# A mixture-of-experts layer on one core: routed experts in jobs of 320 or 256 rows instead of tiles of 128

## The chip, the core and the metric

The kernel runs on one NeuronCore of a Trainium2 chip. TensorE (PE) multiplies: it holds a 128x128 operand that a weight load puts there (PEld in the profile) and streams the columns of the other past it into PSUM, which has eight banks of 512 float32 columns. VectorE (DVE), ScalarE (ACT) and GpSimd (POOL) work on SBUF, DVE and ACT also on PSUM; SyncE (SP) starts most transfers. Each engine takes its instructions in order; semaphores tie them together. The metric is device time in microseconds (us), lower is better.

## The reference, cut to what matters

The program is one block: cross attention, self attention, then this feed-forward part on 1024 tokens (B = 8 sequences of 128) with D = 512, F = 1024 and 8 experts, each token sent to its two best ones. The change is in the routed part.

```python
probs = softmax(xt @ Wg)                       # (1024, 8)
topv, topi = top_k(probs, 2); topv = topv / topv.sum(-1)
cw = zeros((T, E)).at[arange(T)[:, None], topi].set(topv)
h = gelu(einsum('td,edf->tef', xt, Wu))
y = einsum('tef,efd->ted', h, Wd)
moe = einsum('ted,te->td', y, cw)
out = x + gelu(xt @ W1) @ W2 + moe             # shared + routed
```

## The kernel before

**Numbers.** Each product of near float32 precision is three products of a rounded type (float32r): ACT rounds an operand to its high part (a Copy to hu, hd, rowT_h, gT_h), a subtraction gives the rest (lu, ld, rowT_l, gT_l), and PE adds high x high, rest x high and high x rest in one PSUM bank.

**Routing.** Logits, the two best experts and the place of each row are found on DVE (`Routing`). POOL scatters each token's normalized row, with its token number, its two weights and its first expert behind it, into `rows_scratch` in DRAM, where each expert has a region of 8 blocks of 128 rows. All blocks are zeroed during cross attention by SP (L277, 66 transfers). DVE counts rows and makes tables: how many tiles each expert has (`first_i`, L2153) and where each tile's block lies (`where_i`, L2164).

**Tiles.** The shared expert runs on the eight sequences (0 to 5 inside self attention, 6 and 7 at the start of `experts`), then the routed tiles follow, expert by expert, at least two an expert. PE's `tile` (L1979) takes a tile of 128 rows: 24 up products of 512 columns, the rows stationary and the weights streaming (L1988, L1992, L2000), with the result in `up_ps`; eight 128-column transposes of gelu's result (L1976), four of the next tile's rows (L1949); 24 down products of 512 columns (L2012, L2016, L2020). ACT does gelu from PSUM to SBUF (L2060), rounds the transposed result (L2063) and the next rows (L2046), loads the rows after that (L2042). DVE makes the rests (L2124, L2098), picks each row's weight (L2113 to L2118) and scales the result (L2192); POOL adds it to the output by an indirect transfer (L1916).

**Weights.** Two sets of buffers: hu0, hd0, lu0, ld0 (the shared expert, then every second routed one, from the second on) and hu1, hd1, lu1, ld1 (the first, third, ...). SP loads raw weights in eight chunks (L1876) as their buffers come free; ACT rounds them two experts ahead (L2054), POOL makes the rests (L1909); for the first routed expert DVE does (L2170). The first routed expert is known from the start, so its loads are SP's first step in `experts` (L1883). Waits are written by hand; no planner orders anything.

Of the kernel before, what the change touches and what calls it, by code (L numbers as in the profile page):

```python
# [12 lines left out]
P = 128  # L13
# [11 lines left out]
MAX_TILES = B * T // P + 2 * B * T // P + 2 * E  # L25
REGION = B * T // P
ROWS = E * REGION + 2
DC = D // P
# [1756 lines left out]
def experts(nc, room, stage, on, up_ap, down_ap, out_ap, rows_dram, x2, xn3, logits, hu0, hd0, lu0, ld0,  # L1785
# [7 lines left out]
    with ExitStack() as ctx:  # L1793
# [9 lines left out]
        hu = [hu0, sb("hu1", [P, DC, F], F32R)]  # L1803
        hd = [hd0, sb("hd1", [P, FC, D], F32R)]
        lu = [lu0, sb("lu1", [P, DC, F], F32R)]
        ld = [ld0, sb("ld1", [P, FC, D], F32R)]
# [3 lines left out]
        row = bo  # L1810
        y, g = room[:, 1, :], room[:, 2:4, :]
        chosen = sb("chosen", [P, 3])
        hold = sb("hold3", [P, MAX_TILES + 1])
        target = sb("target", [P, 1], U32)
        tag = sb("tag", [P, MAX_TILES + 2, 4])
        thr = sb("thr", [P, NT - 1])
        full = sb("full", [P, E, NT - 1])
        n_tiles = sb("n_tiles", [P, E])
        first = sb("first", [P, E + 1])
        first_i = sb("first_i", [P, E + 1], U32)  # L1820
        SEEN = MAX_TILES + 2
        gap = sb("gap", [P, E - 1])
        number, where = room[:, 0, D - 2 * SEEN:D - SEEN], room[:, 0, D - SEEN:D]
        where_i = sb("where_i", [P, SEEN], U32)
        passed = room[:, 0, 0:SEEN * (E - 1)].rearrange("p (t e) -> p t e", e=E - 1)
        iota = routing.iota

# [4 lines left out]
        rank_ps = ctx.enter_context(nc.psum_tensor("rank_ps", [P, E], F32))  # L1832
        total_ps = ctx.enter_context(nc.psum_tensor("total_ps", [P, 512], F32))
# [4 lines left out]
        firsts_done = sem("firsts_done")  # L1838
        where_done = sem("where_done")
# [13 lines left out]
        out_stored = sem("out_stored")  # L1853

        block = ctx.enter_context(nc.Block())

        def raw_part(i, flat=True):
# [6 lines left out]
        def bounds(eng, e):  # L1864

            lo = eng.value_load(first_i[0:1, bass.ds(e, 1)], min_val=NT, max_val=MAX_TILES - 2)
            hi = eng.value_load(first_i[0:1, bass.ds(e + 1, 1)], min_val=NT + 2, max_val=MAX_TILES)
            return lo, hi

        @block.sync  # L1870
        def _(sp):
            def load_raw(s):

                for i in range(CH):
                    sp.wait_ge(lo_done, CH * (s - 1) + i + 1)
                    sp.dma_start(raw_part(i, False), weight_source(up_ap[s], down_ap[s], i)) \  # L1876
                        .then_inc(raw_in[i], 16)
# [5 lines left out]
            load_raw(1)  # L1883
            for t in range(EARLY):
                store_out(t)
            sp.wait_ge(added, 16 * 2 * NT)
            sp.dma_start(row[:, :], rows_dram[0]).then_inc(row_in, 16)
            load_raw(2)
            for t in range(EARLY, NT):
                store_out(t)  # L1890
            for s in range(3, E + 1):
                load_raw(s)
# [3 lines left out]
        def _(pool):  # L1896
            pool.memset(hold[:, :], 0.0).then_inc(consts, 1)
            pool.iota(thr[:, :], pattern=[[P, NT - 1]], base=P, channel_multiplier=0,
                      allow_small_or_imprecise_dtypes=True).then_inc(consts, 1)
            pool.wait_ge(consts, 2)  # L1900
            pool.memset(thr[:, 0:1], -1.0).then_inc(consts, 1)
            pool.iota(number, pattern=[[1, SEEN]], base=0, channel_multiplier=0,
                      allow_small_or_imprecise_dtypes=True).then_inc(consts, 1)

            def weights_rest(s, chunks):

                for i in chunks:
                    pool.wait_ge(hi_done, s * CH + (i + 1))
                    nc.gpsimd.tensor_tensor(weight_chunk(lu[s % 2], ld[s % 2], i), raw_part(i),  # L1909
                                            weight_chunk(hu[s % 2], hd[s % 2], i), ALU.subtract).then_inc(lo_done, 1)  # L1910

            def add_rows(t):

                pool.wait_ge(y_copied, t + (AHEAD + 1))
                nc.gpsimd.tensor_tensor(hold[:, bass.ds(t, 1)], hold[:, 0:1], hold[:, 0:1], ALU.add)
                pool.indirect_dma_start(  # L1916
                    out=out_ap.rearrange("b t d -> (b t) d"),
                    out_offset=bass.IndirectOffsetOnAxis(
                        ap=target[:, :], axis=0),
                    in_=y[:, :], in_offset=None, bounds_check=B * T - 1, oob_is_err=False,  # L1920
                    compute_op=ALU.add).then_inc(added, 16)

            pool.wait_ge(consts, 4)
            for s in range(NT - 2, NT):
                routing.scatter(pool, s)
            pool.wait_ge(firsts_done, 1)
            pool.wait_ge(out_stored, 16 * NT)
            for e in range(E):
                lo, hi = bounds(pool, e)
                if e + 2 <= E:  # L1930
                    weights_rest(e + 2, range(DC))
                add_rows(lo)
                if e + 2 <= E:
                    weights_rest(e + 2, range(DC, CH))
                with pool.Fori(lo + 1, hi) as t:
                    add_rows(t)
            end = pool.value_load(first_i[0:1, E:E + 1], min_val=NT, max_val=MAX_TILES)  # L1937
            pool.wait_ge(row_in, end * 16 + 32)
            pool.wait_ge(added, end * 16 + NT * 16)
# [3 lines left out]
        def _(pe):  # L1943
            def turn(n, source):

                pe.wait_ge(rowTh_done, n + AHEAD)
                pe.wait_ge(rowTl_done, n + AHEAD)
                for c in range(DC):
                    mm = nc.tensor.transpose(rowT_ps[:, c, :], source[:, c * P:(c + 1) * P], ident[:, :])  # L1949
                mm.then_inc(rowT_done, 1)  # L1950

            def turn_next(t):

                if isinstance(t, int) and t + 1 < NT:
                    turn(t + 1, xn3[:, t + 1, :])
                else:
                    pe.wait_ge(row_in, t * 16 + 32)
                    turn(t + 1, row)

            def rank_last():  # L1960
# [3 lines left out]
                nc.tensor.matmul(rank_ps[:, :], before[:, :], routing.both[:, NT - 1, :], start=True, stop=False)  # L1964
                nc.tensor.matmul(rank_ps[:, :], ones[:, :], routing.heap[:, NT - 1, :], start=False, stop=True) \  # L1965
                    .then_inc(counted, 1)
                nc.tensor.matmul(total_ps[:, 0:E], ones[:, :], routing.both[:, NT - 1, :], start=True, stop=False)  # L1967
                nc.tensor.matmul(total_ps[:, 0:E], ones[:, :], routing.heap[:, NT - 1, :], start=False, stop=True) \  # L1968
# [10 lines left out]
            def tile(t, par, chunks, between=None):  # L1979

                wu, wd, ru, rd = hu[par], hd[par], lu[par], ld[par]
                pe.wait_ge(hi_done, chunks + DC)
# [287 lines left out]
```

## Time and profile before

| | us |
|---|---|
| median of 3 runs | 1538.42 (1536.82 to 1538.68) |
| the profiled execution | 1536.5 |
| its span | 1534.6 |
| cross and self attention, with most of the shared expert | to 1231.7 |
| last two shared tiles | 1231.7 to 1261.4 |
| routed tiles | 1261.4 to 1526.0 |
| last scatter | 1526.0 to 1534.6 |

The page gives each engine's busy time; the views give stretches, groups of instructions and the instructions in order. A matmul's duration is the latency of one; as they are pipelined, its price in a row of them is the distance between starts.

### The profile page before, as it was taken

The numbers are of one execution on the slowest core, as the hardware profiler recorded it, in microseconds if no ns is written. First come the engines' busy times: TensorE is split into PE (matmuls) and PEld (weight loads), VectorE is DVE, ScalarE is ACT, GpSimd is POOL, SyncE is SP. The second block draws the span as 40 slices with busy tenths as digits, with TensorE's granted clock in tenths as the row PEclk, the third lists the DMA queues.
The fourth block names the chain that finished last, engine by engine and source line by source line (L and its number), as shares of the span: only waits on it lengthen the run. The fifth ranks groups of instructions, "written<-read, shape, count | busy, mean of one in ns | idle before, by whom it ended". The sixth has DMA issues, their size and how long they took to land. (4 is left out here: it accounts for less than half of the span.)

```text
span 1534.6 us, 25594 instructions
## 1 busy us (share of the span) xinstructions
PE 1500.0 (98%) x9970; PEld 1211.9 (79%) x9971; DVE 730.9 (48%) x1216; ACT 708.7 (46%) x1195; POOL 705.7 (46%) x559
## 2 busy tenths in 40 slices
PE   8999999999999999999999999989999999999997
PEld 6678888888888888888888888865567778888886
DVE  5124533532731822733543453393466555567552
ACT  3244543543634544453454453343566454454531
POOL 3112931851752572491392194066521116688651
PEclk9999999999999999999999999999999999999999
DMA  6111041022104103104104103106100086567522
GB/s 219 62 56 48 16 132 35 29 90 70 35 31 130 35 29 107 59 12 121 63 1 132 35 29 96 57 14 236 42 28 29 28 286 174 146 196 201 150 37 37
DMA packets 57606, 127.84 MB, mean 83 GB/s; under 512 B 7136, under 2 KB 11296, under 8 KB 57504
## 3 DMA queue, kind: packets, MB, share of 16 engines
q1 hardware_dynamic: 48832, 109.81, 22.2%
q0 software_dynamic: 4304, 8.44, 2.9%
q10 hardware_dynamic: 4368, 8.18, 1.8%
q8 instruction: 70, 1.15, 0.3%
q14 instruction: 32, 0.26, 0.1%
HBM read 94.22 MB, written 33.24 MB: 83 GB/s over the span
## 5 line engine op out<-in xcount | busy, mean ns | idle before, releaser
L307 POOL TENSOR_TENSOR ctx_l<-stage,ctx_h 128x1024 fp32r<-128x1024 f32 x62 | 147.4, 2399 | 481.5 <-ACT ctx_h L693 481.5
L374 PE MATMUL pair_ps<-ctx_h,wk 128*128 128x512 f32 x1024 | 331.2, 394 | 0.0
L374 PE MATMUL pair_ps<-wv,ctx_h 128*128 128x512 f32 x992 | 312.2, 396 | 0.4 <-POOL ctx_l L307 0.4
L801 DVE TENSOR_TENSOR s_top<-ps_s,s_top 128x512 f32<-128x512 f32 x192 | 121.2, 684 | 339.2 <-ACT s L662 339.2
L374 PEld LDWEIGHTS pair_ps<-ctx_h,wk 128*128 128x128 f32 x1024 | 192.2, 188 | 42.7 <-issue 1.2
L374 PEld LDWEIGHTS pair_ps<-wv,ctx_h 128*128 128x128 f32 x992 | 181.3, 188 | 42.4 <-POOL ctx_l L307 0.8
L374 PE MATMUL pair_ps<-ctx_l,wk 128*128 128x512 f32 x512 | 199.5, 390 | 0.0
L644 ACT ACTIVATE vt<-pair_ps 128x512 f32<-128x512 f32 x126 | 75.2, 598 | 267.3 <-PE pair_ps L374 206.1
L374 PE MATMUL pair_ps<-wv,ctx_l 128*128 128x512 f32 x496 | 193.6, 390 | 0.0
L662 ACT ACTIVATE s<-ps_s 128x512 f32<-128x512 f32 x256 | 133.0, 602 | 60.6 <-PE ps_s L438 36.7
L637 ACT ACTIVATE kT<-pair_ps 128x512 f32<-128x512 f32 x128 | 76.6, 598 | 177.2 <-PE pair_ps L374 177.2
L438 PEld LDWEIGHTS ps_s<-qT,kT 64*128 64x128 f32 x2048 | 119.3, 188 | 19.2 <-issue 16.5
L438 PE MATMUL ps_s<-qT,kT 64*128 64x128 f32 x2048 | 131.5, 278 | 0.0
L669 ACT ACTIVATE s<-s 128x1024 f32<-128x1024 f32 x128 | 125.7, 1049 | 4.6 <-DVE s L831 4.6
L803 DVE COPY s_top<-ps_s 128x512 f32<-128x512 f32 x64 | 40.4, 685 | 174.6 <-ACT s L662 174.6
L467 PEld LDWEIGHTS ps_o<-s,vt 128*64 128x64 f32 x2048 | 111.6, 137 | 5.1 <-issue 2.8
L467 PE MATMUL ps_o<-s,vt 128*64 128x128 f32 x2048 | 114.2, 273 | 1.2 <-ACT s L669 1.2
L374 PEld LDWEIGHTS pair_ps<-ctx_l,wk 128*128 128x128 f32 x512 | 96.2, 188 | 19.8 <-issue 1.2
L374 PEld LDWEIGHTS pair_ps<-wv,ctx_l 128*128 128x128 f32 x496 | 93.1, 188 | 19.9
L831 DVE TENSOR_TENSOR s<-s,ps_s 128x2048 f32<-128x2048 f32 x48 | 106.1, 2274 | 0.0
L2060 ACT ACTIVATE wxo<-pair_ps 128x512 f32<-128x512 f32 x46 | 27.6, 599 | 142.6 <-PE pair_ps L2000 142.6
L1909 POOL TENSOR_TENSOR lu<-raw_u,hu 128x1024 fp32r<-128x1024 f32 x28 | 69.2, 2821 | 27.7 <-ACT hd L2054 27.7
(306 smaller groups left out, 2361.5 us busy)
## 6 DMA issues: line engine op xcount, KB each, us to landing
stage<-in_ctx_dram SPq DMA_DIRECT2D x63, 512.0 KB, 4.1
rows_scratch<-bo SPq DMA_DIRECT2D x66, 258.5 KB, 4.7
raw_u<-in_up_dram SPq DMA_DIRECT2D x32, 512.0 KB, 3.5
stage<-in_down_dram SPq DMA_DIRECT2D x16, 512.0 KB, 4.0
raw_e<-in_down_dram SPq DMA_DIRECT2D x16, 512.0 KB, 3.9
bo<-rows_scratch ACTq DMA_DIRECT2D x22, 258.5 KB, 3.0
s<-in_x_dram SPq DMA_DIRECT2D x2, 1024.0 KB, 10.6
q_scratch<-s SPq DMA_DIRECT2D x2, 1024.0 KB, 4.5
```

The lines of the kernel that those rows point to most:

```text
L307: nc.gpsimd.tensor_tensor(lo, raw, hi, ALU.subtract).then_inc(done, 1)
L374: mm = nc.tensor.matmul(out, w(c), m(c), start=(c + k == 0), stop=(c == DC - 1 and k == 2))
L438: mm = nc.tensor.matmul(ps_e[:, 2 * (n % 2) + e, i], kT[rows, p, i * P:(i + 1) * P], qT[rows, p, :], start=True, stop=True)
L467: mm = nc.tensor.matmul(ps_o[e * XD:(e + 1) * XD, p, :], vt[:, (b * MT + t) % RING, h * XD:(h + 1) * XD], s[:, h, t, :], start=(t == 0), s ...
L637: nc.scalar.activation(kT[:, p, :], ps_p[:, NTH[b, "K", g, p] % 2], ACT.Copy).then_inc(k_copied, 1)
L644: nc.scalar.activation(vt[:, nth_v(b, g, t) % RING, :], made, ACT.Copy) \
L662: nc.scalar.activation(s[:, 2 * p + e, 4 * g:4 * g + 4, :], ps_e[:, 2 * (n % 2) + e], ACT.Copy) \
L669: nc.scalar.activation(part, part, ACT.Exp, scale=X_SCALE).then_inc(exp_done, 1)
L801: ins = nc.vector.tensor_tensor(top[:, p, e], bank, top[:, p, e], ALU.max)
L803: ins = nc.vector.tensor_copy(top[:, p, e], bank)
L831: nc.vector.tensor_tensor(s[:, h], s[:, h], largest_score, ALU.subtract).then_inc(shifted, 1)
L1909: nc.gpsimd.tensor_tensor(weight_chunk(lu[s % 2], ld[s % 2], i), raw_part(i), weight_chunk(hu[s % 2], hd[s % 2], i), ALU.subtract).then_in ...
```

## The change

- Rows are taken in jobs, all 320-row jobs first, then the 256-row ones. An expert with at most 256 rows has one short job; one with more has long jobs of 320. A region has 10 blocks, so 83 blocks are zeroed, 12 in a batch instead of 10. Each job's place and expert number come from tables that DVE makes with 27 small instructions (18 before), five of them on 442 elements (three on 294 before), ready after the shared tile 6's row rests (`tables_done`).
- Up products are turned round: 128 weight columns stationary, the job's 320 or 256 rows streaming (rT_h, rT_l, which lie in hu0), so that the result comes out transposed. Each of eight chunks goes into one of four PSUM banks in turn. Gelu works in place in PSUM; ACT then rounds it (gl_h) and DVE makes the rest (gl_l), in hd0 and ld0. The transposes of gelu's result fall away.
- Each job's 2 or 3 blocks of 128 rows have their down products in a bank each. The third block of a long job holds rows 192 to 319, and its first 64 are skipped when scattered.
- One set of weight buffers is left (hu1, hd1, lu1, ld1). Up weights of the next job are rounded and split after the last up product, down weights during the up products. DVE makes all rests, POOL none. Each job turns the next job's rows, always three blocks, ahead of its down products.
- The first job's weights are loaded when the tables are done; ACT rounds two of its chunks before the last shared tile's gelu. PE turns its rows inside that tile. Each job scatters three blocks, a short one too.

The core of the diff (PE's, ACT's and DVE's `job` in this order; the tables, the scaling and the helpers are left out):

```diff
+SHORT, LONG, TILES = 256, 320, 3
+MAX_JOBS = 24
+REGION = 4 * LONG // P
+ROWS = E * REGION + TILES
...
+        rT_h = hu0[:, 0:2, :].rearrange("p a n -> p (a n)")[:, 0:DC * LONG].rearrange("p (c t) -> p c t", c=DC)
+        rT_l = hu0[:, 2:4, :].rearrange("p a n -> p (a n)")[:, 0:DC * LONG].rearrange("p (c t) -> p c t", c=DC)
+        gl_h = hd0[:, :, 0:LONG]
+        gl_l = ld0[:, :, 0:LONG]
+        row = xn3[:, 0:TILES, :]
+        y = [xn3[:, TILES + k, 0:D] for k in range(TILES)]
...
+        ring = [up_ps[:, 0, :], up_ps[:, 1, :]] + [ps[:, :, :].rearrange("p c t -> p (c t)") for ps in (rowT_ps, rank_ps)]
+        turned = [total_ps] + [up_ps[:, n, :].rearrange("p (c t) -> p c t", c=DC) for n in range(2)]
+        sent = [down_ps[:, :]] + [gT_ps[:, n].rearrange("p f t -> p (f t)") for n in range(NH)]
...
+            sp.wait_ge(tables_done, 1)
+            e = chosen_expert(1)
+            for i in range(DC):
+                load_weight(1, i, e)
             sp.wait_ge(added, 16 * 2 * NT)
+            load_row(sp, 1)
+            for i in range(DC, CH):
+                load_weight(1, i, e)
             for t in range(EARLY, NT):
                 store_out(t)
+            between, end = bounds(sp)
+            with sp.Fori(1, end) as q:
+                e = chosen_expert(q + 1)
+                for i in range(CH):
+                    await_low(sp, q, i)
+                    load_weight(q + 1, i, e)
...
+            def add_rows(q):
+                for k in range(TILES):
+                    pool.wait_ge(jadded[k], q * 16)
+                for k in range(TILES):
+                    pool.wait_ge(jy_done, q * TILES + (k + 1 + TILES))
+                    nc.gpsimd.tensor_tensor(hold[:, bass.ds(q * TILES + k, 1)], hold[:, 0:1], hold[:, 0:1], ALU.add)
+                    add_tile(k)
...
+            def turn_job(q, tiles, free=None):
+                for k in tiles:
+                    pe.wait_ge(row_in, q * 32)
+                    if free:
+                        free(k)
+                    for c in range(DC):
+                        mm = nc.tensor.transpose(turned[k][:, c, :], row[:, k, c * P:(c + 1) * P], ident[:, :])
+                    mm.then_inc(jrow_done, 1)
...
+            def job(q, wide):
+                for f in range(FC):
+                    out = ring[f % 4][:, 0:wide]
+                    cols = slice(f * P, (f + 1) * P)
+                    if f >= 4:
+                        pe.wait_ge(jl_done, q * FC + (f - 3))
+                    elif f >= 2:
+                        pe.wait_ge(jl_done, q * FC)
+                    if f == 0:
+                        pe.wait_ge(jrowh_done, q * TILES + TILES)
+                        pe.wait_ge(jrowl_done, q * TILES + TILES)
+                    for c in range(DC):
+                        if f == 0:
+                            pe.wait_ge(wh_done, q * CH + (c + 1))
+                        nc.tensor.matmul(out, wu_h[:, c, cols], rT_h[:, c, 0:wide], start=(c == 0), stop=False)
+                        nc.tensor.matmul(out, wu_h[:, c, cols], rT_l[:, c, 0:wide], start=False, stop=False)
+                    for c in range(DC):
+                        if f == 0:
+                            await_low(pe, q, c)
+                        mm = nc.tensor.matmul(out, wu_l[:, c, cols], rT_h[:, c, 0:wide], start=False, stop=(c == DC - 1))
+                    mm.then_inc(jup_done, 1)
+                turn_job(q + 1, range(TILES), lambda k: pe.wait_ge(jl_done, q * FC + (4 + k)) if k else None)
+                tiles = -(-wide // P)
+                for k in range(tiles):
+                    rows = slice(k * P, (k + 1) * P) if k < 2 else slice(LONG - P, LONG)
+                    pe.wait_ge(jy_done, q * TILES + (k + 1))
+                    if k == 0:
+                        for f in range(FC):
+                            if f % 2 == 0:
+                                pe.wait_ge(wh_done, q * CH + (DC + f // 2 + 1))
+                            pe.wait_ge(jh_done, q * FC + (f + 1))
+                            nc.tensor.matmul(sent[k], gl_h[:, f, rows], wd_h[:, f, :], start=(f == 0), stop=False)
+                        for f in range(FC):
+                            pe.wait_ge(jl_done, q * FC + (f + 1))
+                            nc.tensor.matmul(sent[k], gl_l[:, f, rows], wd_h[:, f, :], start=False, stop=False)
+                        for f in range(FC):
+                            if f % 2 == 0:
+                                await_low(pe, q, DC + f // 2)
+                            mm = nc.tensor.matmul(sent[k], gl_h[:, f, rows], wd_l[:, f, :], start=False, stop=(f == FC - 1))
+                    else:
+                        for f in range(FC):
+                            nc.tensor.matmul(sent[k], gl_h[:, f, rows], wd_h[:, f, :], start=(f == 0), stop=False)
+                            mm = nc.tensor.matmul(sent[k], gl_l[:, f, rows], wd_h[:, f, :], start=False, stop=False)
+                            mm = nc.tensor.matmul(sent[k], gl_h[:, f, rows], wd_l[:, f, :], start=False, stop=(f == FC - 1))
+                            if k == tiles - 1 and f % 2 and f < FC - 1:
+                                mm.then_inc(wd_free, 1)
+                    mm.then_inc(jdown_done, 1 if k < tiles - 1 else 1 + TILES - tiles)
...
+            def round_weights(q, i):
+                act.wait_ge(raw_in[i], q * 16 + 16)
+                nc.scalar.activation(weight_chunk(wu_h, wd_h, i), wraw_part(i), ACT.Copy).then_inc(wh_done, 1)
+            def round_rows(q):
+                for k in range(TILES):
+                    act.wait_ge(jrow_done, q * TILES + (k + 1))
+                    part = slice(0, P) if k < 2 else slice(3 * P - LONG, P)
+                    nc.scalar.activation(rT_h[:, :, columns(k)], turned[k][:, :, part], ACT.Copy).then_inc(jrowh_done, 1)
+            def job(q, wide):
+                act.wait_ge(tag_taken, q + 1)
+                load_row(act, q + 1)
+                for f in range(FC):
+                    up = ring[f % 4][:, 0:wide]
+                    act.wait_ge(jup_done, q * FC + (f + 1))
+                    nc.scalar.activation(up, up, ACT.Gelu).then_inc(jgelu_done, 1)
+                    act.wait_ge(jgelu_done, q * FC + (f + 1))
+                    nc.scalar.activation(gl_h[:, f, 0:wide], up, ACT.Copy).then_inc(jh_done, 1)
+                    if f < 4:
+                        if f < 3:
+                            act.wait_ge(wd_free, q * 3 + (f + 1))
+                        else:
+                            act.wait_ge(jdown_done, q * TILES)
+                        round_weights(q, DC + f)
+                round_rows(q + 1)
+                for i in range(DC):
+                    round_weights(q + 1, i)
...
+            for t in range(EARLY, NT):
+                shared(t)
+                if t + 2 == NT:
+                    for i in range(2):
+                        round_weights(1, i)
+            for i in range(2, DC):
+                round_weights(1, i)
+            round_rows(1)
...
+            def job(q, wide):
+                for f in range(FC):
+                    dve.wait_ge(jh_done, q * FC + (f + 1))
+                    nc.vector.tensor_tensor(gl_l[:, f, 0:wide], ring[f % 4][:, 0:wide], gl_h[:, f, 0:wide], ALU.subtract) \
+                        .then_inc(jl_done, 1)
+                    if f in (1, 2, 3, 4):
+                        weights_rest(q, DC + f - 1)
+                rows_rest(q + 1)
+                for i in range(DC):
+                    weights_rest(q + 1, i)
+                take_tags(q + 1)
+                finish(q)
```

## Rows read from the trace of the kernel before

**Rows 1.** The page, section 1: busy time, share of the span, instructions of each engine.

```profile
PE 1500.0 (98%) x9970; PEld 1211.9 (79%) x9971; DVE 730.9 (48%) x1216; ACT 708.7 (46%) x1195; POOL 705.7 (46%) x559
```

**Rows 2.** Busy time by stretch; columns: stretch, length, busy by engine, clock, DMA.

```profile
1261.40:1526.00 264.60, 264.60 (x1261) 214.78 (x1259) 146.99 (x189) 109.92 (x158) 167.98 (x96) 1.00 0.52 141
1526.00:1534.60 8.60, 0.06 (x1) 0.00 (x0) 0.87 (x2) 0.00 (x0) 1.93 (x3) 0.80 0.09 11
```

**Rows 3.** PE in time order, two routed tiles; columns: start, length, line, names, count.

```profile
1292.50 0.60 PE L1976 MATMUL gT_ps<-on,wxo 128*128 128x128 f32 x4
1292.93 0.60 PE L1949 MATMUL rowT_ps<-on,bo 128*128 128x128 f32 x4
...
1295.87 2.04 PE L2016 MATMUL down_ps<-hd,gT_l 128*128 128x512 f32 x8
1297.75 2.04 PE L2020 MATMUL down_ps<-ld,gT_h 128*128 128x512 f32 x8
1299.62 1.07 PE L1988 MATMUL pair_ps<-hu,rowT_h 128*128 128x512 f32 x4
...
1310.25 1.98 PE L2020 MATMUL down_ps<-ld,gT_h 128*128 128x512 f32 x8
1312.06 1.07 PE L1988 MATMUL pair_ps<-hu,rowT_h 128*128 128x512 f32 x4
```

**Rows 4.** Groups by line, routed stretch; columns: names, count, busy us, mean ns, idle.

```profile
L1909 POOL TENSOR_TENSOR lu<-raw_u,hu 128x1024 fp32r<-128x1024 f32 x28 | 69.2, 2821 | 27.7 <-ACT hd L2054 27.7
...
L2020 PEld LDWEIGHTS down_ps<-ld,gT_h 128*128 128x128 f32 x168 | 31.6, 188 | 7.1
...
L2124 DVE TENSOR_TENSOR gT_l<-gT_ps,gT_h 128x512 fp32r<-128x512 f32 x42 | 29.1, 692 | 75.5 <-ACT gT_h L2063 75.4
...
L2060 ACT ACTIVATE wxo<-pair_ps 128x512 f32<-128x512 f32 x42 | 25.2, 599 | 134.1 <-PE pair_ps L2000 134.1
...
L2054 ACT ACTIVATE hu<-raw_u 128x1024 fp32r<-128x1024 f32 x25 | 24.5, 1047 | 8.6 <-issue 8.6
...
L2170 DVE TENSOR_TENSOR ld<-raw_e,hd 128x1024 fp32r<-128x1024 f32 x1 | 1.2, 1221 | 0.0
```

**Rows 5.** Durations of single lines, in ns: least, median, most.

```profile
L454 PE MATMUL ps_m<-diag,ones_r x8: 277/277/278, 143.4 to 997.9; 128*128 128x256 f32 x8
...
L2020 PE MATMUL down_ps<-ld,gT_h x184: 388/389/400, 1247.1 to 1525.7; 128*128 128x512 f32 x184
```

**Rows 6.** PE in order of time, self attention: 256-column and 8-column products.

```profile
1163.11 1.13 PE L1289 MATMUL bank<-wq,qlT 64*128 64x256 f32 x8
1164.18 1.09 PE L1192 MATMUL bank<-ident,wxo 128*128 128x128 f32 x8
...
1177.57 1.04 PE L1187 MATMUL pair_ps<-wg,wqlT 128*128 128x8 f32 x8
1178.46 2.07 PE L1354 MATMUL bank<-lu,rowT_h 128*128 128x512 f32 x8
```

**Rows 7.** DVE in order of time, late routed tile: instructions that wait for their predecessor.

```profile
1509.86 0.20 DVE L2113 TENSOR_SCALAR chosen<-tag,iota 128x1 f32 x1
1510.21 0.22 DVE L2115 SCALAR_TENSOR_TENSOR chosen<-tag,chosen 128x1 f32 x1
```

**Rows 8.** DMA issues; columns: names, count, KB each, us to landing.

```profile
raw_u<-in_up_dram SPq DMA_DIRECT2D x32, 512.0 KB, 3.5
```

**Rows 9.** All engines in order of time, last shared tiles.

```profile
1247.24 0.18 DVE L2164 CAST where_i<-wxo 128x42 uint32<-128x42 f32 x1
...
1253.72 0.60 ACT L2060 ACTIVATE wxo<-pair_ps 128x512 f32<-128x512 f32 x1 [1.58 <-PE pair_ps L2000]
```

**Rows 10.** Who waited for whom, SP's queue; columns: us, times, longest.

```profile
SPq L222 <- POOL ctx_l L307: 616.7, 51, 46.5
```

**Rows 11.** POOL in order of time, the end.

```profile
1528.07 1.56 POOL L1916 DMA_INDIRECT out_dram<-wxo,target  x1 [0.54 <-issue]
1532.77 0.18 POOL L1940 TENSOR_TENSOR hold<-hold 128x1 f32<-128x1 f32 x1 [3.14 <-DMA out_dram<-wxo,target]
```

More of the change, by code:

```diff
@@ L1802, in experts @@
         NH = F // 512
[L1803 to L1806, printed above, removed]
+        SEEN = MAX_JOBS + 2
+        wu_h = sb("hu1", [P, DC, F], F32R)
+        wd_h = sb("hd1", [P, FC, D], F32R)
+        wu_l = sb("lu1", [P, DC, F], F32R)
+        wd_l = sb("ld1", [P, FC, D], F32R)
         raw_u = sb("raw_u", [P, DC, F])
@@ L1821, in experts @@
[L1821 to L1825, printed above, removed]
-        iota = routing.iota
+        g = room[:, 2:4, :]
+        hold = bo[:, 10 * SEEN:10 * SEEN + TILES * SEEN]
+        target = sb("target", [P, TILES], U32)
+        weight = bo[:, 0:SEEN * TILES].rearrange("p (t k) -> p t k", k=TILES)
@@ new lines, in experts @@
+        token = bo[:, SEEN * TILES:2 * SEEN * TILES].rearrange("p (t k) -> p t k", k=TILES)
+        same = sb("same", [P, TILES])
+        other = sb("other", [P, TILES])
+        skipped = sb("skipped", [P, TILES])
+        thr = sb("thr", [P, 4])
+        full = sb("full", [P, E, 4])
+        jobs = sb("jobs", [P, 2, E])
+        first = sb("first", [P, 2, E + 1])
+        ends = sb("ends", [P, 2])
+        ends_i = sb("ends_i", [P, 2], U32)
+        to_place = sb("to_place", [P, 2 * E + 1])
@@ L1903, in _ @@
+            pool.iota(number[:, :], pattern=[[1, SEEN]], base=0, channel_multiplier=0,
                       allow_small_or_imprecise_dtypes=True).then_inc(consts, 1)
[L1905 to L1910, printed above, removed]
@@ L1927, in _ @@
+            between, end = bounds(pool)
+            for k in range(TILES):
+                add_tile(k)
             pool.wait_ge(out_stored, 16 * NT)
[L1928 to L1936, printed above, removed]
@@ L2026, in _ @@
             pe.sem_inc(down_done, EARLY)
-            turn(EARLY, xn3[:, EARLY, :])
-            tile(EARLY, 0, 0, rank_last)
-            for t in range(EARLY + 1, NT):
-                tile(t, 0, 0)
-            pe.wait_ge(firsts_done, 1)
-            with pe.Fori(0, E // 2) as j:
-                for k in range(2):
-                    with pe.Fori(*bounds(pe, j * 2 + k)) as t:
-                        tile(t, 1 - k, j * (2 * CH) + CH * (k + 1))
+            pe.sem_inc(wd_free, 2 * 3)
+            pe.sem_inc(jdown_done, TILES)
+            pe.sem_inc(jrow_done, TILES)
+            pe.sem_inc(jup_done, FC)
+            turn(EARLY)
+            shared(EARLY, rank_last)
+            for t in range(EARLY + 1, NT):
+                shared(t)
+            pe.wait_ge(tables_done, 1)
+            between, end = bounds(pe)
+            with pe.Fori(1, between) as q:
+                job(q, LONG)
+            with pe.Fori(between, end) as q:
+                job(q, SHORT)
         @block.scalar
         def _(act):
-            def load_row(n):
-                place = act.value_load(where_i[0:1, bass.ds(n, 1)], min_val=0, max_val=ROWS - 1)
-                act.wait_ge(tag_taken, n)
-                act.dma_start(row[:, :], rows_dram[bass.ds(place, 1)].rearrange("o p d -> (o p) d")).then_inc(row_in, 16)
             def round_row(n):
@@ L2046, in round_row, with shared @@
                 nc.scalar.activation(rowT_h[:, :, :], rowT_ps[:, :, :], ACT.Copy).then_inc(rowTh_done, 1)
-            def round_weights(s, first, chunks=range(CH)):
-                for i in chunks:
-                    act.wait_ge(raw_in[i], 16 * (s + 1))
-                    if i == DC and first is not None:
-                        act.wait_ge(down_done, first)
-                    nc.scalar.activation(weight_chunk(hu[s % 2], hd[s % 2], i), raw_part(i), ACT.Copy) \
-                        .then_inc(hi_done, 1)
-            def tile(t):
+            def shared(t):
                 for n in range(NH):
@@ L2149, in _ @@
[L2149 to L2153 removed]
+            tables()
             hidden_rest(EARLY)
             row_rest(EARLY + 1)
[L2156 to L2157 removed]
@@ L2195, in perceiver_block @@
+            take_tags(1)
+            dve.wait_ge(tables_done, 1)
+            between, end = bounds(dve)
+            with dve.Fori(1, between) as q:
+                job(q, LONG)
+            with dve.Fori(between, end) as q:
+                job(q, SHORT)
 def perceiver_block(nc, x, ctx_t, xq, xk, xv, xo, xbo, sq, skd, svd, sku, svu, so, gate, up, down, out):
```

337 lines of the change are left out of this document (183 added, 154 removed).

## The prediction

> **What bounds the kernel now.** I read the page's busy times first: PE is busy 98% of the span, every other engine under half [rows 1]. An average over stages, so I went on to the busy time by stretch: in the routed experts, 264.6 us of the 1534.6, PE is busy all the time and the granted clock is full (2.4 GHz) [rows 2]. PE sets the end there; DVE, ACT and POOL are worth nothing unless they make PE wait. After PE's last product 8.6 us remain. Next PE's own order of work, tile by tile [rows 3]: what a tile costs is a number of products times a price. Eight 512-column products take 1.88 us (235 ns each, 1295.87 to 1297.75) in one expert and 1.81 us (226 ns, 1310.25 to 1312.06) in the next. The dear ones stream the weights from hu1, hd1, lu1, ld1, the cheap ones from hu0, hd0, lu0, ld0. Four 128-column transposes take 0.43 us, 108.5 ns each. A tile is 48 products and 12 transposes: 48 x 226 + 12 x 108.5 = 12.15 us of the measured 12.44 (1299.62 to 1312.06), so it loses only some 0.3 us to waits.
>
> **How many jobs.** The router of the reference, evaluated on its inputs, gives the experts 260, 314, 175, 221, 301, 186, 291 and 300 rows. That is 3, 3, 2, 2, 3, 2, 3, 3 tiles, 21 in all, as the 168 = 21 x 8 weight loads of a line show [rows 4]. After the change none exceeds 320, so there are five jobs of 320 rows and three of 256. One expert above 320 would cost a whole job more.
>
> **PE's work in a job.** Up products now stream 320 or 256 rows against 128x128 weights: 8 x 12 = 96 of them a job. The price of such a product isn't in the trace. Alone, a rounded product takes 277 ns for 256 columns and 389 ns for 512 [rows 5]: 112 ns for 256 columns, 0.4375 ns a column. rT lies in hu0, so I start from 226 ns: 320 columns 142 ns, 256 columns 114 ns. From below, in proportion to columns: 141 and 113. From above: a 256-column product of another kind costs 1.07/8 = 134 ns, and adding the 64 columns 162 for 320; a pair of load and 8-column product costs 0.89/8 = 111 ns, a floor that a weight load sets [rows 6]. As 114 is so near that floor I take 118, and 143 for 320. Down products keep their form (24 a tile), but always stream wd from the dear buffers: 235 ns. Transposes of gelu vanish; each job turns three row tiles, 12 transposes, whatever its width.
> Long job: 96 x 0.143 + 12 x 0.1085 + 72 x 0.235 = 13.7 + 1.3 + 16.9 = 31.95 us. Short job: 11.3 + 1.3 + 11.3 = 23.9 us. Five and three: 231.5 us.
> Against before, by part: 264 of the 504 up products cost 235 ns and 240 cost 226, so up goes from 116.3 to 102.6 us (-13.7); 168 gelu transposes go (-18.2); 12 more row transposes (+1.3); down all at 235 (+2.1). What is left of the 264.6, 4.7 us, was waits.
>
> **What must stay hidden during the up products.** Per chunk ACT does gelu in place, waits for itself, then rounds. ACT takes 599 ns for 512 columns and 1047 for 1024, 0.875 a column [rows 4]: 0.43 us for 320, 0.375 for 256. An instruction that waits for its predecessor's semaphore starts some 0.15 us after it (DVE, [rows 7]). So a chunk costs ACT about 1.1 us (long) or 1.0 (short), and four chunks carry a weight rounding of 1.05: 13 or 12.2 us against 13.7 or 11.3 of PE. DVE adds 0.49 or 0.42 a chunk (from 692 at 512) and four rests of 1.22 [rows 4]. Queued behind the gelu wait on ACT are the roundings, and behind those on DVE the rests. PE waits for chunks 4 and 5 before it may turn row tiles 2 and 3 into the same banks. Long: chunk 5 is free at 13.7 us, wanted at 14.6, hidden. Short: free at 12.9, wanted at 12.1, so 0.8 us lost. With 0.1 to 0.2 for the rest I take 0.1 us a long job and 1.0 a short one: 3.5 us, routed stage 235.0. In place in PSUM an ACT instruction doesn't occur before; below nothing it can't go by more than those 2.4 us of short jobs; from above, both ACT passes at 599 ns, the stalls grow to 0.7 and 2.9 us, 9 us more.
>
> **What must stay hidden under the down products.** One buffer of weights now: the next job's up weights can be rounded only when the last up product is done, U. ACT: last chunk (1.0), three rows (0.6, 0.6, 0.4), four roundings (4.2), U+7.0. DVE follows with rests of 1.22: the last ends at U+8.7. The next job starts at U+12.6 (short) or U+18.2 (long), so the cover is 3.9 us and the cost nothing. If the cover went, each us late is one on PE, eight times. DVE's tags and output scaling come behind these and end before its first wait of the next job matters. SP's loads go one chunk behind each rest, most of a job ahead of use, against 3.5 us to landing [rows 8]. POOL loses its subtractions (2.8 us each, [rows 4]) and keeps three scatters a job.
>
> **The start.** The first job's expert is known only from the tables, so its weights are no longer fetched early. DVE's last table instruction starts at 1247.24 now [rows 9]; some ten more small instructions and a few of 442 elements put it near 1251. SP issues, the first two chunks land some 3.5 to 4.6 us on, and ACT must round both before it may do the gelu of the last shared tile, which starts at 1253.72 now and then near 1257.1: 3.4 us of PE. Twelve transposes in place of four, +0.9; the row rests, +0.5. Together +4.8; between +0.9 (all landed in time) and +8 (the rows late as well). The 17 more blocks of zeros in cross attention are SP's: it waits 616.7 us for POOL there [rows 10], so nothing.
>
> **The end.** The last job is short: its second and third output go out after PE. POOL needs a 0.18 us step, 0.54 of issue and 1.56 for a scatter, and then waits for it to land [rows 11]: one more scatter, +2.3 (0 to 3).
>
> **Sum.** -29.6 (264.6 to 235.0) + 4.8 + 2.3 = -22.5 us. The profiled execution took 1536.5 (span 1534.6 and 1.9 around it), 1.9 under the median of the runs, 1538.42. So 1514.0 on its scale, 1515.9 on that of the median: 1516.
>
> **Rivals.**
> A, the above, 1516, chance 0.63.
> B, faster but with less: short products cost 162 and 134 ns (480 x 19 + 288 x 16 = +13.7 us), or gelu in PSUM paces the chunks (+9): 1525 to 1530. For it: the 134 ns row [rows 6]. Against: the 277 ns row. Chance 0.22.
> C, the preparation isn't under the down products: rests at POOL's 2.8 us instead of 1.22, or one late load, leave three us open at each of the eight job boundaries, 24 us: 1540, no change. For it: the single buffer, and DVE in line behind ACT. Against: 3.9 us of cover and rests at 1.22. Chance 0.08.
> D, slower: weight loads don't hide behind short products. Then a pair costs the floor of 111 plus 0.4375 a column beyond 8: 247 and 220 ns, +104 x 480 + 102 x 288 = +79 us: 1595. It turns the change into a loss once an up product costs 29 ns more than I took (22.5 us / 768). Against it: at 512 columns a pair costs 226, not 111 + 220. Chance 0.07.
> The Trainium skill, "TensorE: Matmul & The Clock Gate" (Part 3, what overlaps and what doesn't), says that a weight load overlaps a running product only where the row groups differ; all products here use all rows, so by that rule it would be D, 1595. The trace disagrees at 512 columns (226 ns a pair), and shows nothing at 320.
>
> **Range and chances.** Low: products at 141 and 113 (-2.4), no short-job stall (-2.4), start at +0.9 (-3.9): 1507. High: B whole, 1530, with 1 for the start: 1531. C and D stay outside, 0.15. Faster by over 0.2% (3.1 us, about what a measurement of this kernel tells from no change): A and B, 0.85. Within: C, 0.08. Slower: D, 0.07.
>
> **What would show it.** The up lines: eight groups of 12 products a job with spacings near 143 and 118 ns; transposes falling from 12 a tile to 12 a job; PE gaps under 0.2 us in long jobs and near 1 us in short ones, ended by DVE's rests; no gap at job starts; a gap of 3 to 4 us ahead of the last shared tile's gelu transposes, ended by ACT; some 11 us behind PE's last product. Wrong would be a gap at every job's first product (C), spacings above 172 ns (D), or more than eight jobs.

## The result, and the profile after

The changed kernel took 1513.41 us (median, 1513.15 to 1514.69) beside 1538.35 of the kernel before on the same chip: ratio 0.9841 [0.9824, 0.9858]. The profiled execution took 1513.15, its span 1511.3. The span fell by 23.3 us where -22.5 was forecast; the parts are further off than the sum.

The page's busy times answer to [rows 1]:

```profile
PE 1473.2 (97%) x10086; PEld 1210.0 (80%) x10086; DVE 725.4 (48%) x1277; ACT 712.5 (47%) x1248; POOL 583.5 (39%) x523
```

Busy time by stretch of the changed kernel (columns as in [rows 2]): a part of the last shared tile, the routed experts, the end.

```profile
1259.40:1263.00 3.60, 3.60 (x10) 2.83 (x10) 3.44 (x4) 2.49 (x3) 0.00 (x0) 0.50 1.07 391
...
1268.35:1501.93 233.58, 233.58 (x1369) 210.37 (x1368) 141.46 (x243) 119.84 (x216) 38.54 (x44) 1.00 0.61 189
1501.93:1511.30 9.37, 0.16 (x1) 0.00 (x0) 1.59 (x4) 0.00 (x0) 3.72 (x5) 0.72 0.34 41
```

The routed stretch fell from 264.6 to 233.6 us (-31.0), PE without a gap and at full clock. It starts 7.0 us later (1268.35 for 1261.39), and 0.8 us more lie behind PE's last product.

The changed kernel in order of time (columns as in [rows 3]): a long job's second up block, then a short job from its beginning to the next.

```profile
1270.20 0.31 PE L2106 MATMUL pair_ps<-hu 128*128 128x320 f32 x1
...
1271.96 0.31 PE L2106 MATMUL rowT_ps<-hu 128*128 128x320 f32 x1
...
1429.74 0.28 PE L2106 MATMUL pair_ps<-hu 128*128 128x256 f32 x1
...
1431.37 0.37 ACT L2193 ACTIVATE pair_ps<-pair_ps 128x256 f32<-128x256 f32 x1 [13.69 <-PE pair_ps L2111]
1431.77 0.38 ACT L2195 ACTIVATE hd<-pair_ps 128x256 fp32r<-128x256 f32 x1
...
1436.93 0.28 PE L2106 MATMUL pair_ps<-hu 128*128 128x256 f32 x1
...
1438.37 0.28 PE L2106 MATMUL rowT_ps<-hu 128*128 128x256 f32 x1
...
1440.22 0.42 DVE L2329 TENSOR_TENSOR ld<-pair_ps,hd 128x256 fp32r<-128x256 f32 x1
...
1441.25 0.60 PE L2041 MATMUL total_ps<-on,xn 128*128 128x128 f32 x4
1441.69 1.04 PE L2041 MATMUL pair_ps<-on,xn 128*128 128x128 f32 x8
...
1442.48 2.12 PE L2123 MATMUL down_ps<-hd 128*128 128x512 f32 x8
...
1444.44 2.03 PE L2126 MATMUL down_ps<-hd,ld 128*128 128x512 f32 x8
1444.46 4.63 DVE L2304 TENSOR_TENSOR lu<-raw_u,hu 128x1024 fp32r<-128x1024 f32 x4
1446.31 2.04 PE L2130 MATMUL down_ps<-ld,hd 128*128 128x512 f32 x8
...
1453.80 0.28 PE L2106 MATMUL pair_ps<-hu 128*128 128x256 f32 x1
```

A block of 12 up products takes 1.76 us at 320 rows (1270.20 to 1271.96, 147 ns each) and 1.44 at 256 (120 ns). Twelve transposes take 1.23 us (1441.25 to 1442.48), eight down products 1.87 (234 ns). The last rest of the next job's up weights ends at 1449.09, the next job starts at 1453.80: 4.7 us of cover.

The start of the routed experts, in order of time:

```profile
1251.07 1.94 SPq L1919 DMA_DIRECT2D raw_u<-in_up_dram  x4
...
1255.95 1.06 ACT L2177 ACTIVATE hu<-raw_u 128x1024 fp32r<-128x1024 f32 x1 [0.28 <-DMA raw_u<-in_up_dram]
1256.91 1.06 ACT L2168 ACTIVATE wxo<-pair_ps 128x512 f32<-128x512 f32 x2
1257.54 1.97 PE L2031 MATMUL gT_ps<-on,wxo 128*128 128x128 f32 x8 [3.67 <-ACT wxo L2168]
...
1259.43 3.75 PE L2077 MATMUL down_ps<-hd,gT_h 128*128 128x512 f32 x8
1262.98 2.38 PE L2081 MATMUL down_ps<-hd,gT_l 128*128 128x512 f32 x8
1265.20 0.60 PE L2041 MATMUL total_ps<-on,xn 128*128 128x128 f32 x4
```

ACT waits for two landings ahead of the gelu and PE for the gelu, 3.67 us, as forecast. What follows was not: the granted clock stays at its lower level, 1.2 GHz, until some way into the second eight products. The same products in the kernel before, at full clock:

```profile
1255.82 2.09 PE L2012 MATMUL down_ps<-hd,gT_h 128*128 128x512 f32 x8
1257.74 2.00 PE L2016 MATMUL down_ps<-hd,gT_l 128*128 128x512 f32 x8
1259.58 1.98 PE L2020 MATMUL down_ps<-ld,gT_h 128*128 128x512 f32 x8
```

From 1257.54 to 1265.20 pass 7.66 us for 8 transposes and 16 products that take some 4.6 at full clock (8 x 0.11, 1.92 and 1.84): 3.0 us. The products account for 2.0 of them (3.55 and 2.22 for 1.92 and 1.84). The transposes account for up to 1.0, an upper bound, as at full clock PE might have waited there for ACT's rounding of their result.

### The profile page after: what moved, and what is told of

The parts are those of the page before. It is cut to its first block and busy times, and to the rows that moved or that the text cites. A ratio compares the mean times of both kernels' runs of the same rounds, so it can differ in the third digit from the quotient of the medians.

```text
span 1511.3 us, 25621 instructions
## 1 busy us (share of the span) xinstructions
PE 1473.2 (97%) x10086; PEld 1210.0 (80%) x10086; DVE 725.4 (48%) x1277; ACT 712.5 (47%) x1248; POOL 583.5 (39%) x523
## 5 line engine op out<-in xcount | busy, mean ns | idle before, releaser
L375 PEld LDWEIGHTS pair_ps<-wv,ctx_l 128*128 128x128 f32 x496 | 93.2, 188 | 19.9
L1985 POOL TENSOR_TENSOR bo<-bo 128x1 f32 x24 | 6.2, 257 | 195.8 <-DVE xn L2314 195.8
L339 POOL TENSOR_TENSOR wxo<-s 128x512 f32<-128x512 f32 x56 | 71.9, 1284 | 10.1 <-ACT s L670 5.0
```

Of the source, the lines that this page charges most:

```text
L339: link(nc.gpsimd.tensor_tensor(room, parts[0], parts[1], ALU.add))
L375: mm = nc.tensor.matmul(out, w(c), m(c), start=(c + k == 0), stop=(c == DC - 1 and k == 2))
```

## Experiments

They test four things: what the gain is made of, whether the preparation's cover carries, what sets the start, and what makes a product dear. All are timed beside the kernel before. Differences of 1 or 2 us between whole times say little: the first job's loads are issued anywhere from 1250.9 to 1256.1 in the profiles below, in kernels that don't differ ahead of that. Stretches of the trace tell more.

### The gain in parts

**e4_transposes**: the removed transposes are put back as work without a use.

```diff
+                for n in range(2 * tiles):
+                    for c in range(DC):
+                        nc.tensor.transpose(total_ps[:, c, :], ident[:, :], ident[:, :])
                 turn_job(q + 1, range(TILES), ...)
```

> Eight transposes of 128 columns for each block of a job are put back on PE ahead of the row transposes, 168 in all, their result unused. Theory (PE's own work sets the end, and the transposes that went were worth their price): 168 x 102.5 ns = +17.2 us, 1530.6. Rival (the gain came from waits on ACT and DVE that went with the transposes, and PE has room): under +5, below 1518.

Measured 1532.45 (1530.25 to 1534.28), ratio 0.9974 [0.9964, 0.9983]. The routed stretch takes 251.87 us, 18.3 more, 109 ns for each of the 168. The theory holds: what PE no longer issues is won in full.

**e7_all_320**: the three short jobs run at 320 rows.

```diff
-                job(q, SHORT)
+                job(q, LONG)
```

> The three short jobs run 320 wide with three blocks. Theory (PE's work sets the end of a job): 3 x (14.08 - 11.51 + 16.95 - 11.32) = +24.6 us, 1538. Rival (ACT paces the up products of short jobs, and wider ones would hide that): +17 or less, below 1531.

Measured 1537.37 (1534.93 to 1538.45), ratio 0.9999 [0.9989, 1.0009]; routed stretch 258.18 us, eight times 32.27. The short form alone carries 24.6 us, as much as the whole change brings.

**e5_two_banks**: the up products go round two PSUM banks instead of four.

```diff
-                    out = ring[f % 4][:, 0:wide]
+                    out = ring[f % 2][:, 0:wide]
...
-                    if f >= 4:
-                        pe.wait_ge(jl_done, q * FC + (f - 3))
-                    elif f >= 2:
-                        pe.wait_ge(jl_done, q * FC)
+                    if f >= 2:
+                        pe.wait_ge(jl_done, q * FC + (f - 1))
...
-                turn_job(q + 1, range(TILES), lambda k: pe.wait_ge(jl_done, q * FC + (4 + k)) if k else None)
+                turn_job(q + 1, range(TILES), lambda k: pe.wait_ge(jl_done, q * FC + (6 + k)) if k else None)
```

ACT's and DVE's jobs use the same two banks. Two of the row tiles are turned in these banks, so here the turning waits for the rests of the last two chunks instead of the fifth and sixth.

> The up products go round two PSUM banks instead of four. Theory (a chunk's gelu, rounding and rest take 1.3 to 1.5 us, with a weight rounding on ACT and a weight rest on DVE in between 2.5 and more, against a chunk period of 1.76 or 1.44 us on PE): about 1 us a long job and 2.5 a short one, +12, 1525 (1520 to 1530). Rival (two banks are enough): 1513.

Measured 1525.04 (1524.04 to 1526.85), ratio 0.9926 [0.991, 0.9943]; routed stretch 245.27, +11.7. Who waited for whom on PE from 1266 us on (columns: us in total, times, longest):

```profile
PE pair_ps L2041 <- DVE ld L2327: 4.6, 8, 0.6
PE pair_ps L2104 <- DVE ld L2327: 2.0, 1, 2.0
```

The changed kernel has no row at all in this view: with four banks the chain of gelu, rounding and rest never holds PE. Of the other 5.1 us of e5, 3.0 lie in the short jobs' blocks, whose first product starts late (1.64 us a block, 1441.91 to 1443.55, for 1.44), and 1.7 around the turning, which takes 2.08 us in a long and 1.91 in a short job instead of 1.23, its wait included. The total is the expected one, the shares are not: 0.9 us a long job, 1.7 a short one, and 2.3 once, in the first job.

### The cover

**e6_late_turn**: the next job's rows are turned behind the down products, which uncovers all that follows from them.

```diff
-                turn_job(q + 1, range(TILES), lambda k: pe.wait_ge(jl_done, q * FC + (4 + k)) if k else None)
                 tiles = -(-wide // P)
...
                     mm.then_inc(jdown_done, 1 if k < tiles - 1 else 1 + TILES - tiles)
+                turn_job(q + 1, range(TILES), lambda k: pe.wait_ge(jl_done, q * FC + (4 + k)) if k else None)
```

> The next job's rows are turned behind the down products instead of ahead of them, so that rounding and splitting its rows and, behind them on ACT and DVE, its up weights are no longer under the down products. Theory (all of that chain, 7.9 us from the first transpose to the last rest, is hidden now): some 6 us at each of eight boundaries, and half clock after each gap, +50 to +70, 1563 to 1583. Rival (only the rows' own chain shows, the weights catch up under the up products): 2.5 us each, +20, 1533.

Measured 1570.22 (1567.98 to 1572.32), ratio 1.0216 [1.0199, 1.0234]. PE's waits from 1266 us on, and then the busy time of the first 7.7 us of a job behind one of them:

```profile
PE pair_ps L2106 <- ACT hu L2177: 17.1, 25, 1.7
PE pair_ps L2111 <- DVE lu L2304: 2.8, 5, 0.8
```

```profile
1306.20:1313.90 7.70, 7.21 (x23) 5.75 (x24) 7.34 (x15) 3.23 (x5) 0.64 (x2) 0.56 0.62 207
```

The routed stretch (1272.06 to 1549.90) is 44.2 us longer, and only 19.9 are waits. The granted clock falls behind the gaps (0.56 here), and the same products take longer there. The end grows too: the last outputs' scaling stands on DVE behind the rests that now come late, and the first of the last scatters starts at 1558.88, some 9 us after PE's last instruction. The loss is that of rival C and more; the place of the turning is what the change lives on.

### The start

**e1_gelu_first**: ACT rounds all of the first job's up weights behind the last shared tile.

```diff
-                if t + 2 == NT:
-                    for i in range(2):
-                        round_weights(1, i)
-            for i in range(2, DC):
+            for i in range(DC):
                 round_weights(1, i)
```

> ACT rounds all four up chunks of the first job behind its work for the last shared tile, none ahead of that tile's gelu. Theory (the rounding ahead of the gelu, waiting for its transfers, stalls PE 3.67 us, and the half clock after that gap costs another 2.3): the gap and the half clock go, some 5.5 us, 1508. Rival (the first job's weights and rows arrive too late anyway, the wait only moves to its first product): no change, 1513.

Measured 1511.85 (1510.67 to 1514.64), ratio 0.984 [0.9818, 0.9862]. PE in order of time:

```profile
1256.87 0.65 PE L2031 MATMUL gT_ps<-on,wxo 128*128 128x128 f32 x4 [0.25 <-ACT wxo L2168]
1257.45 2.05 PE L2077 MATMUL down_ps<-hd,gT_h 128*128 128x512 f32 x8
1259.34 1.98 PE L2081 MATMUL down_ps<-hd,gT_l 128*128 128x512 f32 x8
1264.79 0.63 PE L2041 MATMUL total_ps<-on,xn 128*128 128x128 f32 x4 [3.48 <-DMA xn<-rows_scratch]
```

The theory's 5.5 us didn't come. The wait for the gelu fell to 0.25 us, and a wait of 3.48 for the rows took its place: hidden behind the first, it was next. From the issue of the loads to the first job's product it is 14.6 us (1253.40 to 1267.96) where the change has 17.3, 2.7 us less; the clock stayed full, which alone is worth 2 to 3.

**e3_both**: e1 with 32 unused bytes ahead of hu1 (e2, below).

```diff
+        sb("room32", [P, 8])
         wu_h = sb("hu1", [P, DC, F], F32R)
...
+            for i in range(DC):
                 round_weights(1, i)
```

> The two edits before together. Theory: they lie in different stretches and add up, -10.2 us, 1503. Rival (one of them only moves a wait): 1508 or 1513, as that edit alone does.

Measured 1510.85 (1508.9 to 1512.65), ratio 0.9829 [0.9808, 0.9851]. It shows the same wait of 3.49 us and 14.7 us from issue to product. Neither part brought what was expected of it.

**e10_best**: e1, the first job's rows loaded ahead of its weights, and the buffers of e9 (below).

```diff
-            for i in range(DC):
-                load_weight(1, i, e)
             sp.wait_ge(added, 16 * 2 * NT)
             load_row(sp, 1)
+            for i in range(DC):
+                load_weight(1, i, e)
```

> The exchanged buffers, ACT's four roundings of the first job behind the last shared tile, and SP's two loads of the first job's rows ahead of its weights. Theory (between the tables and the first job DMA is the bound, at full share for some 15 us, so PE waits for whatever is loaded last of what it needs): PE's wait of 3.5 us for the rows goes, a wait for the up weights of 1 to 2 us takes its place, the first job starts 15.0 us or less after its loads are issued instead of 17.3, and with the cheap down products the time is 1507. Rival (the rows and not DMA as a whole were the bound): no wait is left and the first job starts 12.5 us after the issue, 1504. Second rival (the order of the loads changes nothing, since all share the same engines): 14.6 us as with the roundings moved alone, 1508.

Measured 1513.79 (1513.43 to 1515.07), ratio 0.9848 [0.9831, 0.9865]. In order of time, and busy time by stretch (the last two columns are DMA's busy share and GB/s):

```profile
1264.87 1.06 ACT L2178 ACTIVATE hu<-raw_u 128x1024 fp32r<-128x1024 f32 x1 [0.34 <-DMA raw_u<-in_up_dram]
1265.83 0.58 ACT L2185 ACTIVATE hu<-total_ps 128x512 fp32r<-128x512 f32 x1
...
1268.31 0.41 PE L2107 MATMUL pair_ps<-hu 128*128 128x320 f32 x1 [3.50 <-DVE hu L2320]
```

```profile
1264.00:1268.30 4.30, 0.81 (x4) 0.34 (x2) 3.64 (x6) 2.83 (x5) 0.00 (x0) 1.00 1.05 388
```

The rows came in time; the up weights didn't, and the rows' rounding stands behind theirs on ACT. It is 14.1 us from issue to product: of the three orders each has its own wait of some 3.5 us, while DMA is at its full share. The time didn't follow (1507 by the theory): in this profile the loads are issued 3.2 us later than in the changed kernel's, and the routed stretch, cheap products expected, takes 234.7. As far as these three orders show, the start is bounded by the loading of the first job between the tables and its first product. That it would end sooner with the down weights and the stores held back wasn't tried, nor was rounding the rows ahead of the last weight chunk on ACT.

### What makes a product dear

The prediction took from [rows 3] that products on hu1, hd1, lu1 and ld1 cost 235 ns and those on hu0, hd0, lu0 and ld0 226, and took that as given. Four kernels ask for the reason.

**e2_aligned** and **e8_old_aligned**: by the compiled program's addresses the four buffers start 32 bytes past a multiple of 64; 32 unused bytes put them on one, in the changed kernel (e2) and in the kernel before (e8).

```diff
+        sb("room32", [P, 8])
         wu_h = sb("hu1", [P, DC, F], F32R)
```

```diff
+        sb("room32", [P, 8])
         hu = [hu0, sb("hu1", [P, DC, F], F32R)]
```

> 32 bytes of unused space ahead of hu1, so that hu1, hd1, lu1 and ld1 start on multiples of 64 bytes as hu0, hd0, lu0 and ld0 do. Theory (the 235 ns of a product that streams from hd1 or ld1 come from its start address): 504 down products at 226 instead of 235 ns, -4.7 us, 1508.7, and the up products, which stream from hu0, stay at 147 and 120. Rival (the dear products come from what else goes on while these buffers are in use): no change, 1513.

> The kernel before with the same 32 bytes ahead of hu1. Theory (start address): the 528 products of the first, third, fifth and seventh expert's eleven tiles go from 235 to 226 ns, -5.0 us, 1533.4. Rival: no change, 1538.4.

Measured 1512.41 (1509.85 to 1514.83), ratio 0.9846 [0.9821, 0.987], and 1535.99 (1534.38 to 1537.06), ratio 0.999 [0.998, 0.9999]. PE of e2, and of e8 in a dear expert:

```profile
1285.86 2.03 PE L2131 MATMUL down_ps<-ld,hd 128*128 128x512 f32 x8
1287.73 0.39 PE L2134 MATMUL gT_ps<-hd 128*128 128x512 f32 x1
```

```profile
1272.69 2.03 PE L2021 MATMUL down_ps<-ld,gT_h 128*128 128x512 f32 x8
1274.56 0.63 PE L1989 MATMUL pair_ps<-hu,rowT_h 128*128 128x512 f32 x2
```

Still 1.87 us for eight, 234 ns. The theory falls: nothing like the 4.7 us came. What did come is small: in e2 the routed stretch takes 232.56 us, 1.0 less, of which 0.6 are the 256-row products, at 118 ns instead of 120. (The theory had also overlooked cross attention, whose buffers start 32 past a multiple of 64 and whose products take 227 ns.)

**e9_low_weights**: the pairs hd0, ld0 and hd1, ld1 change roles.

```diff
-        gl_h = hd0[:, :, 0:LONG]
-        gl_l = ld0[:, :, 0:LONG]
+        gl_h = other_h[:, :, 0:LONG]
+        gl_l = other_l[:, :, 0:LONG]
...
+        wd_h, wd_l = hd0, ld0
```

> The whole change, with two pairs of buffers exchanged: a job's down weights are rounded into hd0 and ld0, its gelu lies in hd1 and ld1. Theory (what a down product costs goes by the place that the 512 columns are streamed from: hd1 and ld1 lie behind byte 131072 of a partition, hd0 and ld0 before it, and cross attention's cheap products, 227 ns, stream from a buffer that starts 32 past a multiple of 64, so alignment isn't it): down products fall from 234 to 226 or 227 ns, 504 of them, -3.8 to -4.5 us, routed stretch 229.4, time 1509.3. Rival (the price belongs to the products' order, three different pairs of operands in turn, or to the gelu's 320-column rows as the stationary operand): they stay at 234 and the time at 1513.4.

> The changed kernel itself, beside the two others on the same chip, since differences of 1 to 5 us are in question: 1513.4 on the first chip, 0.984 of the time of the kernel before.

Measured 1514.13 (1513.11 to 1515.62), ratio 0.9852 [0.9835, 0.9869], beside 1514.81 (1512.78 to 1515.87), ratio 0.9853 [0.9834, 0.9872], of the changed kernel (e11). Eight down products of e9 take 1.87 us, 1286.23 to 1288.10:

```profile
1286.23 2.03 PE L2127 MATMUL down_ps<-hd,ld 128*128 128x512 f32 x8
1288.10 2.03 PE L2131 MATMUL down_ps<-ld,hd 128*128 128x512 f32 x8
```

So the buffer that is streamed isn't the reason either. What all dear products share is a pair of operands that start at different places within 128 bytes, and all cheap ones have them at the same: that is the last theory.

**e12_same_place**: 352 unused bytes ahead of hu1.

```diff
+        sb("room352", [P, 88])
         wu_h = sb("hu1", [P, DC, F], F32R)
```

> The whole change, with 352 unused bytes of each partition ahead of hu1, so that all buffers of weights, rows and gelu start 64 bytes past a multiple of 128 (and at the same place within 2048). Before, hu1, hd1, lu1 and ld1 start 96 past a multiple of 128, with the smaller pad 0 past, hu0, hd0, lu0, ld0, rowT and gT 64 past. Theory (a product is dear when its two operands start at different places within a stretch of at least 128 bytes): all cheap products known so far have both operands at the same place (64 and 64 in the shared experts and in every second expert before, 32 and 32 in cross attention), all dear ones at different places (96 and 64, with the pad 0 and 64, with the buffers exchanged 64 and 96). Down products fall from 234 to 226.5 ns, -3.9 us; the up products, which also have operands at 96 and 64, fall by up to the same 8 ns each, from 147 and 120 to 139 and 112, up to -6 us more. Time 1504 to 1510, and 1504 if the up products share the price. Rival (it is the place of these buffers in the memory, or the order of the products): 234, 147 and 120 ns stay, 1514.

Measured 1511.83 (1509.48 to 1514.67), ratio 0.9833 [0.9817, 0.9849]. PE in order of time, and the routed stretch:

```profile
1281.07 0.31 PE L2107 MATMUL rowT_ps<-hu 128*128 128x320 f32 x1
...
1282.83 0.31 PE L2107 MATMUL rank_ps<-hu 128*128 128x320 f32 x1
...
1287.75 1.98 PE L2127 MATMUL down_ps<-hd,ld 128*128 128x512 f32 x8
1289.57 1.98 PE L2131 MATMUL down_ps<-ld,hd 128*128 128x512 f32 x8
1291.38 0.39 PE L2134 MATMUL gT_ps<-hd 128*128 128x512 f32 x1
...
1296.82 0.39 PE L2134 MATMUL gT_ps<-hd 128*128 128x512 f32 x1
...
1302.26 0.30 PE L2107 MATMUL pair_ps<-hu 128*128 128x320 f32 x1
```

```profile
1270.42:1500.43 230.01, 230.01 (x1369) 209.90 (x1368) 141.40 (x243) 119.88 (x216) 38.59 (x44) 1.00 0.63 192
```

Eight down products take 1.82 us: 227 ns, with the same buffers and the same order that cost 234. The routed stretch loses 3.6 us (233.58 to 230.01; the changed kernel's second profile, e11, has 233.57). The up products don't change (1.76 us for 12), so this part of the theory is wrong. The run also bounds the stretch that counts. In a long job's second and third block the stationary rows start 512 and 768 bytes further on (rows 128 and 192, 4 bytes each), while the weights start where they did, and the 24 products of each block still take 5.44 us (1291.38 to 1296.82, 1296.82 to 1302.26), 227 ns. As 768 is a multiple of 256 and not of 512, the stretch isn't longer than 256 bytes; as places 32 and 64 bytes apart are dear, it isn't shorter than 128. Which of the two it is stays open. In the whole time the 3.6 us can't be told from the changed kernel's, as the intervals overlap; the gain stands on the stretch.

## Why the prediction came out as it did

**PE's order of work.** Jobs, products and transposes came as counted, five long and three short. The up price was a little low: 147 and 120 ns for 143 and 118, 2.5 us over 480 and 288 products. Rival D, every weight load in the open, is out: of the 120 ns of a product, its 256 columns take 107 (0.42 ns a column, from 227 ns at 512 columns and 120 at 256), which leaves no room for a load whose pair with 8 columns takes 111 [rows 6]. D would have followed from the rule that a weight load overlaps a running product only where the row groups differ (the Trainium skill, "TensorE: Matmul & The Clock Gate", Part 3, what overlaps and what doesn't). The trace disagrees with it at 147 and 120 ns as it did at 226. Down products took 234 ns for 235.

**The up chain.** This step failed: 1.0 us a short job and 0.1 a long one were charged (3.5 us), and none came. ACT starts the rounding 0.03 us after the end of a gelu of 0.37 (1431.37, 1431.77), not 0.15, a distance taken from DVE [rows 7]. A chunk with a weight rounding takes ACT 1.64 us (the next gelu starts at 1433.00) instead of some 2.05, one without about 0.7 instead of 1.0. The rest of the sixth chunk, the last that PE's turning waits for, ends at 1440.64, 10.9 us into the job, instead of 12.9, and is wanted only at about 1442.1, by the last four of the twelve transposes. Five long jobs of 32.27 us and three short ones of 24.06 (1429.74 to 1453.80) give 233.5; forecast were 231.5 and 3.5 of stalls, 235.0.

**The cover** was 4.7 us for the 3.9 worked out, and e6 shows that it is needed.

**The start** failed in size, +7.0 for +4.8. The wait for the gelu (3.67 for 3.4) and the eight more transposes (0.8 of the 1.23 us) were right, and PE arrived 0.7 us earlier than before. The term left out is the slow clock behind the wait: 2.0 us in the products and up to 1.0 in the transposes. e1 shows that the wait is ACT's order only on its surface: the first job's rows and weights land no sooner.

**The end** cost 0.8 for the 2.3 forecast. The tail of the changed kernel, POOL in order of time:

```profile
1504.01 1.56 POOL L1973 DMA_INDIRECT out_dram<-xn,target  x1 [0.53 <-DVE xn L2314]
...
1505.96 1.56 POOL L1973 DMA_INDIRECT out_dram<-xn,target  x1 [0.16 <-issue]
1509.14 0.18 POOL L2003 TENSOR_TENSOR bo<-bo 128x1 f32<-128x1 f32 x1 [1.62 <-DMA out_dram<-xn,target]
```

The second scatter starts 1.95 us behind the first, but it has landed 1.62 us after its issue ends, against 3.14 of the single one [rows 11], so the scatter more costs 0.4 us. Why the landing was shorter isn't shown.

Routed 1.4 better, start 2.2 worse, end 1.5 better: the errors cancel to 0.8 us. The range and the sign held by the mechanism, the closeness of the sum partly by chance.

## What to carry to other kernels

Count what PE issues, price it by rows, and then prove the cover of everything that was moved under it: here removed instructions paid in full, and a lost cover cost more than its waits. A new gap on PE is priced with the slow clock behind it, and removing one wait is worth only the distance to the next late input. Look at where the two operands of a product start, before a price that differs between two buffers is taken as given.

## What the runs showed that was not expected

- A 512-column product of rounded operands costs 226 to 227 ns where both start at the same place within a stretch of 128 or 256 bytes, and 233 to 235 where they don't; products of 320 columns cost 147 either way, those of 256 columns 118 to 120, and why is open.
- The prices of 227, 147 and 120 ns for 512, 320 and 256 columns all lie 13 to 14 ns over one column a cycle at 2.4 GHz.
- After waits of like length the clock behaves differently. Behind the wait for the gelu, 3.64 to 3.87 us, eight products took 3.55 or 3.56 us instead of 1.92 in five profiles (the changed kernel, e4, e7, e11, e12) and 2.41 to 2.60 in four (e2, e5, e6, e9); behind 3.48 in e1 the transposes ran at full clock. The clock's share of the start isn't the same in every execution.
- DMA at its full share moved 391 GB/s between 1259.40 and 1263.00, stores among the loads.
